# Loading the first half of x in two transfers and the adapters' second factor later

## The edit

The first half of x comes in two transfers of two token tiles, and each is turned when it has landed. The second factor is loaded behind x (on one queue) and behind the router weights (on the other), is turned after the first half's `adapter_in`, and is split into high and low apart from the first factor: its high part behind the second half of x on ScalarE, its low part behind `xa_lo` of the first half on VectorE. `adapter_out` waits for both parts. Six warm-up products run ahead of x instead of eight.

```diff
-    WARM = 8
+    WARM = 6
...
-            for t in range(NH):
-                tiles = slice(t * TPH, (t + 1) * TPH)
-                sp.dma_start(x_sb[:, tiles, :], x_tok[:, tiles, :]).then_inc(x_in[t], 16)
-                if t == 0:
-                    sp.dma_start(cond_a_sb[:], cond_a.rearrange("a r d -> (a r) d")).then_inc(cond_ab_in, 16)
-                    load_cond_b(sp, 1)
+            for q in range(2):
+                tiles = slice(2 * q, 2 * q + 2)
+                sp.dma_start(x_sb[:, tiles, :], x_tok[:, tiles, :]).then_inc(x_first_in[q], 16)
+            sp.dma_start(cond_a_sb[:], cond_a.rearrange("a r d -> (a r) d")).then_inc(cond_a_in, 16)
+            sp.dma_start(x_sb[:, TPH:NT, :], x_tok[:, TPH:NT, :]).then_inc(x_second_in, 16)
+            load_cond_b(sp, 1)
...
             act.dma_start(cond_w_sb[:], cond_w.rearrange("(k p) d -> p k d", p=P)).then_inc(cond_w_in, 16)
+            act.dma_start(router_sb[:], router_w).then_inc(router_in, 16)
             load_cond_b(act, 0)
-            act.dma_start(router_sb[:], router_w).then_inc(router_in, 16)
...
-            act.wait_ge(abT_ready, 1)
-            nc.scalar.activation(condT_hi[:, 0:4, :].rearrange("p b c -> p (b c)"), abT_ps[:, :],
-                                 ACT.Copy).then_inc(ab_hi_done, 1)
+            act.wait_ge(aT_ready, 1)
+            nc.scalar.activation(condT_hi[:, 0:KD, :].rearrange("p b c -> p (b c)"), aT_ps[:, 0:D],
+                                 ACT.Copy).then_inc(a_hi_done, 1)
             x_high(1)
+            act.wait_ge(bT_ready, 1)
+            nc.scalar.activation(condT_hi[:, KD:2 * KD, :].rearrange("p b c -> p (b c)"), bT_ps[:, 0:D],
+                                 ACT.Copy).then_inc(b_hi_done, 1)
...
                 dve.wait_ge(xa_hi_done, t + 1)
                 nc.vector.tensor_tensor(xa_lo[:], xa[:], xa_hi[:].bitcast(F32), ALU.subtract).then_inc(xa_lo_done, 1)
                 if t == 0:
+                    cond_low(slice(KD, 2 * KD), bT_ps[:, 0:D], b_hi_done, b_lo_done)
                     x_low(1)
...
+            for q in range(2):
+                pe.wait_ge(x_first_in[q], 16)
+                for k in range(KD):
+                    for j in (2 * q, 2 * q + 1):
+                        mm = transpose_x(0, k, j)
+                    if q:
+                        mm.then_inc(xT_ready, 1)
...
+            def transpose_b():
+
+                pe.wait_ge(cond_b_in, 16 * KD)
+                pe.wait_ge(w_lo_done, 1)
+                for o in range(KD):
+                    mm = nc.tensor.transpose(bT_ps[:, o * P:(o + 1) * P],
+                                             cond_b_sb[:, o, :, :].rearrange("p a r -> p (a r)"), ident[:])
+                mm.then_inc(bT_ready, 1)
...
                 pe.wait_ge(xa_hi_done, t + 1)
+                pe.wait_ge(b_hi_done, 1)
+                pe.wait_ge(b_lo_done, 1)
                 for o in range(KD):
                     product(h_ps[o][t][:, :], b_xa[o], ("hi hi", "lo hi"), first=False, last=False)
...
             weight_in(0, 0)
             transpose_router()
-            transpose_x(1)
+            transpose_second()
             adapter_in(0)
+            transpose_b()
             weight_in(0, 1)
             adapter_out(0)
             adapter_in(1)
```

More of the change, by code:

```diff
@@ L256, in adaln_moe_ffn @@
         up_ps = [ctx.enter_context(nc.psum_tensor(f"up_ps{t}", [P, HALF], F32)) for t in range(NH)]
-        wT_ps, abT_ps = gate_ps[0], gate_ps[1]
+        wT_ps, aT_ps, bT_ps = gate_ps[0], gate_ps[1], gate_ps[0]
         routerT_ps = up_ps[1]
@@ L273, in adaln_moe_ffn @@
         late_ps = [up_ps, gate_ps]
-        x_in = [sem(f"x_in{t}") for t in range(NH)]
+        x_first_in = [sem(f"x_first_in{q}") for q in range(2)]
+        x_second_in = sem("x_second_in")
         cond_w_in = sem("cond_w_in")
-        cond_ab_in = sem("cond_ab_in")
+        cond_a_in = sem("cond_a_in")
+        cond_b_in = sem("cond_b_in")
         router_in = sem("router_in")
@@ L286, in adaln_moe_ffn @@
         wT_ready = sem("wT_ready")
-        abT_ready = sem("abT_ready")
+        aT_ready = sem("aT_ready")
+        bT_ready = sem("bT_ready")
         routerT_ready = sem("routerT_ready")
@@ L291, in adaln_moe_ffn @@
         w_lo_done = sem("w_lo_done")
-        ab_hi_done = sem("ab_hi_done")
-        ab_lo_done = sem("ab_lo_done")
+        a_hi_done = sem("a_hi_done")
+        a_lo_done = sem("a_lo_done")
+        b_hi_done = sem("b_hi_done")
+        b_lo_done = sem("b_lo_done")
         x_hi_done = sem("x_hi_done")
@@ L419, in load_cond_b @@
             engine.dma_start(cond_b_sb[:, k, :, :],
-                             cond_b[:, k * P:(k + 1) * P, :].rearrange("a p r -> p a r")).then_inc(cond_ab_in, 16)
+                             cond_b[:, k * P:(k + 1) * P, :].rearrange("a p r -> p a r")).then_inc(cond_b_in, 16)
         block = ctx.enter_context(nc.Block())
@@ L844, in cond_low @@
                 dve.wait_ge(high, 1)
-                nc.vector.tensor_tensor(condT_lo[:, blocks, :].rearrange("p b c -> p (b c)"), ps[:, :],
+                nc.vector.tensor_tensor(condT_lo[:, blocks, :].rearrange("p b c -> p (b c)"), ps,
                                         condT_hi[:, blocks, :].rearrange("p b c -> p (b c)").bitcast(F32),
                                         ALU.subtract).then_inc(low, 1)
-            cond_low(slice(4, 8), wT_ps, w_hi_done, w_lo_done)
-            cond_low(slice(0, 4), abT_ps, ab_hi_done, ab_lo_done)
+            cond_low(slice(2 * KD, 4 * KD), wT_ps[:, :], w_hi_done, w_lo_done)
+            cond_low(slice(0, KD), aT_ps[:, 0:D], a_hi_done, a_lo_done)
             dve.wait_ge(routerT_ready, 1)
@@ L1236, in _, with transpose_x, transpose_second, transpose_a @@
                 nc.tensor.matmul(up_ps[1][:, 0:P], ident[:], ident[:], start=True, stop=True)
-            def transpose_x(t):
-                pe.wait_ge(x_in[t], 16)
+            def transpose_x(t, k, j):
+                return nc.tensor.transpose(acc[k][t][:, j * P:(j + 1) * P],
+                                           x_sb[:, t * TPH + j, k * P:(k + 1) * P], ident[:])
+            for q in range(2):
[5 more added lines that the diff above has]
+                        mm.then_inc(xT_ready, 1)
+            def transpose_second():
+                pe.wait_ge(x_second_in, 16)
                 for k in range(KD):
                     for j in range(TPH):
-                        mm = nc.tensor.transpose(acc[k][t][:, j * P:(j + 1) * P],
-                                                 x_sb[:, t * TPH + j, k * P:(k + 1) * P], ident[:])
+                        mm = transpose_x(1, k, j)
                     mm.then_inc(xT_ready, 1)
-            transpose_x(0)
+            def transpose_a():
+                pe.wait_ge(cond_a_in, 16)
+                for k in range(KD):
+                    mm = nc.tensor.transpose(aT_ps[:, k * P:(k + 1) * P], cond_a_sb[:, k * P:(k + 1) * P], ident[:])
+                mm.then_inc(aT_ready, 1)
+            def transpose_b():
[5 more added lines that the diff above has]
+                mm.then_inc(bT_ready, 1)
             pe.wait_ge(cond_w_in, 16)
@@ L1252, in _ @@
             mm.then_inc(wT_ready, 1)
[L1253 to L1259, removed]
+            transpose_a()
             def transpose_router():
@@ L1282, in adapter_in @@
                 a_x = [(*a_block(k), xT_hi[:, k, cols], xT_lo[:, k, cols]) for k in range(KD)]
-                pe.wait_ge(ab_hi_done, 1)
+                pe.wait_ge(a_hi_done, 1)
                 pe.wait_ge(x_hi_done, (t + 1) * KD)
@@ L1289, in adapter_in @@
                 product(xa_ps[t][:, :], a_x, ("hi lo",), first=False, last=False)
-                pe.wait_ge(ab_lo_done, 1)
+                pe.wait_ge(a_lo_done, 1)
                 product(xa_ps[t][:, :], a_x, ("lo hi",), first=False).then_inc(xa_ready, 1)
```

## The program it belongs to

```python
H = jnp.einsum('btd,od->bto', x, W)                  # W: 256 x 256
xa = jnp.einsum('btd,brd->btr', x, A[adapter_idx])   # A: 8 x 16 x 256, the first factor
delta = jnp.einsum('btr,bor->bto', xa, Bm[adapter_idx])   # Bm: 8 x 256 x 16, the second factor
h = H + delta * scalings[adapter_idx][:, None, None]
probs = softmax(h @ router_w.T)                      # 16 experts
top_vals, top_idx = top_k(probs, 4)                  # then made to sum to 1
y_e = (silu(h @ w_gate[e]) * (h @ w_up[e])) @ w_down[e]
shared = silu(h @ sh_gate) * (h @ sh_up) @ sh_down
out = x + sum_of_top_vals_times_y_e + sigmoid(h @ sh_gate_w) * shared
```

## The kernel as it stood

| What | Value |
| --- | --- |
| Median of 3 runs | 203.48 us (202.52 to 203.59) |
| The profiled execution's own time | 201.86 us |
| Its span, first to last instruction | 200.0 us |
| TensorE (PE) busy | 189.3 us, 95% |
| VectorE (DVE) busy | 138.7 us, 69% |
| ScalarE (ACT) busy | 105.5 us, 53% |
| GpSimd (POOL) busy | 91.7 us, 46% |
| Granted TensorE clock, mean | 0.994 of full speed |
| Moved by DMA | 37.42 MB, 187 GB/s |

### Its profile

One profiled execution on the slowest core, in us unless ns is written; L12 is line 12 of the kernel. 1 busy time (PEld: TensorE's weight loads), 2 busy tenths in 40 slices (PEclk: granted clock), 3 DMA queues, 4 the chain that ended last, 5 costly groups with the idle time before them and its releaser, 6 DMA issues.

```text
span 200.0 us, 4029 instructions
## 1 busy us (share of the span) xinstructions
PE 189.3 (95%) x1115; PEld 153.2 (77%) x1115; DVE 138.7 (69%) x402; ACT 105.5 (53%) x270; POOL 91.7 (46%) x117
## 2 busy tenths in 40 slices
PE   6899999999999989699999999999999999998990
PEld 6677779978888877477877787778777777777990
DVE  0467233687889988598998776646669756667684
ACT  2437668535264455687878775656545344534000
POOL 6000320153131097898898925777747554440000
PEclk9999999999999999999999999999999999999997
DMA  5999999999706978952123931445433122126992
GB/s 147 248 367 322 344 336 273 240 170 216 240 13 228 351 264 258 352 187 80 57 81 76 216 109 57 154 149 146 161 129 107 57 75 84 54 79 202 380 362 111
DMA packets 30656, 37.42 MB, mean 187 GB/s; under 512 B 4697, under 2 KB 26026, under 8 KB 30378
## 3 DMA queue, kind: packets, MB, share of 16 engines
q1 hardware_dynamic: 26130, 27.83, 46.8%
q0 software_dynamic: 3024, 8.98, 15.2%
q10 hardware_dynamic: 1480, 0.34, 0.8%
HBM read 22.97 MB, written 9.98 MB: 165 GB/s over the span
## 4 chain that ended last, share of the span: by engine, by line
PE 55%; SPq 16%; DMA 13%; DVE 8%; issue 4%; POOL 1%; ACT 1%; DVEq 1%; POOLq 0%
PE gate_ps L1484 27%; PE acc L1524 13%; DMA down_short<-in_L_ffn_w_down_dram 10%; SPq L445 10%; PE up_ps L1460 3%; DMA rows<-h_rows,slot_token 3%; DVE lane_hot L981 3%; PE acc L1494 2%; PE acc L1495 2%; SPq L449 2%; PE up_ps L1554 1%; DVE up_ps L919 1%; DVE inner_lo L926 1%; SPq L440 1%; PE gate_ps L1554 1%
## 5 line engine op out<-in xcount | busy, mean ns | idle before, releaser
L1484 PE MATMUL gate_ps<-routed_gu,hg 128*128 x188 | 63.4, 459 | 0.0
L1484 PEld LDWEIGHTS gate_ps<-routed_gu,hg 128*128 128x128 f32 x188 | 32.2, 190 | 10.0
L574 POOL DMA_INDIRECT picks<-y,slot_dest x28 | 28.6, 1022 | 24.0 <-DVE y L1137 21.6
L563 POOL DMA_INDIRECT rows<-h_rows,slot_token x32 | 31.8, 993 | 7.7 <-issue 6.8
L789 ACT ACTIVATE r_silu<-gate_ps 128x176 f32<-128x176 f32 x47 | 14.9, 318 | 28.8 <-PE gate_ps L1484 28.7
L1095 DVE TENSOR_TENSOR r_inner<-gate_ps,r_silu 128x112 f32<-128x112 f32 x47 | 12.8, 273 | 21.2 <-ACT r_silu L789 21.0
L1137 DVE SCALAR_TENSOR_TENSOR y<-acc,weights,y 128x256 f32 x47 | 22.5, 479 | 7.1 <-issue 3.4
L533 POOL TENSOR_TENSOR shared_gu_lo<-shared_gu,gu_hi 128x256 fp32r<-128x256 f32 x10 | 7.8, 802 | 39.6 <-ACT gu_hi L747 24.4
L727 ACT ACTIVATE hg<-hs 128x256 f32 x47 | 19.3, 411 | 2.8 <-ACT hs L708 0.7
L1105 DVE TENSOR_TENSOR innerT_lo<-acc,innerT_hi 128x256 fp32r<-128x256 f32 x47 | 19.4, 414 | 0.0
L796 ACT ACTIVATE innerT_hi<-acc 128x256 fp32r<-128x256 f32 x47 | 18.1, 385 | 1.1 <-PE acc L1495 1.1
(11 more groups left out here) (213 smaller groups left out, 437.2 us busy)
## 6 DMA issues: line engine op xcount, KB each, us to landing
picks<-zeros SPq DMA_DIRECT2D x1, 4096.0 KB, 13.9
pick_sb<-picks SPq DMA_DIRECT2D x7, 512.0 KB, 7.1
routed_gu<-in_L_ffn_w_gate_dram SPq DMA_DIRECT2D x8, 352.0 KB, 5.2
routed_gu<-in_L_ffn_w_up_dram SPq DMA_DIRECT2D x8, 352.0 KB, 6.0
down_short<-in_L_ffn_w_down_dram SPq DMA_DIRECT2D x2, 1024.0 KB, 20.4
y<-zeros SPq DMA_DIRECT2D x2, 1024.0 KB, 8.3
down_w<-in_L_ffn_w_down_dram SPq DMA_DIRECT2D x1, 1792.0 KB, 16.7
y<-zeros SPq DMA_DIRECT2D x12, 128.0 KB
```

The lines of the kernel that those rows point to most:

```text
L563: nc.gpsimd.indirect_dma_start(rows[:, t % ROWS, :], None, h_rows, bass.IndirectOffsetOnAxis(ap=slot_token[:, t:t + 1], axis=0)).then_inc( ...
L574: nc.gpsimd.indirect_dma_start(picks, bass.IndirectOffsetOnAxis(ap=slot_dest[:, t:t + 1], axis=0), y[:, t % RING, :], None).then_inc(sent[ ...
L1484: mm = nc.tensor.matmul(rgu_ps[b][:, 0:2 * I], hg[:, b, k, :], routed_gu[:, bass.ds(expert[v], 1), k, :].rearrange("p o c -> p (o c)"), st ...
```

## Timing with the edit

The edit cost 1.7% of the run time.

The kernel after takes 206.5 us (median of 4 runs, 206.05 to 206.68), the kernel before 203.0 us in the same comparison (4 runs, 202.51 to 203.59): a ratio of 1.0168, 95% interval 1.0128 to 1.0208. It is slower by 3.5 us, and the time lies outside the range of the prediction.

A forecast was written before the change was run, and what follows sets the result against it. TensorE was taken to set the pace of the first 16 us, with `xa` held near 12.95. About 1.1 us delay at `adapter_out`, 0.53 us of it slack, left some 0.5: 203.5 + 0.5 = 204.0 us, range 203.0 to 205.1.

The forecast's parts named there:

- The wait for the low part: At the first `adapter_out`: it waits for VectorE's low part behind `xa_lo`, starting at 15.4 to 15.5 us, 1.1 later than 14.36.
- four moved transposes: On TensorE ahead of the first `adapter_out`: they only fill the gap while it waits, with no other work to take.
- An earlier first product: Start of the kernel: x transposes begin on half the data, so the first product could start some 0.5 us earlier.
- The wait of 0.58 us for the second factor: On TensorE ahead of the first products: the change removes this 0.58 us wait.
- `xa` held by the adapter indices: On VectorE: `xa` needs `adapter_coef`, which hangs on indices awaited until 11.32 us, so it stays near 12.95 whatever TensorE gained.
- The slack at the down weights: Near 55 us: ScalarE idles 1.76 us until the weights land, VectorE 0.53 behind it; 0.53 of about 1.1 us is absorbed.
- The prediction's own way to a slower time: Down weights land later too, or VectorE's slack is missing: all 1.1 to 1.3 us comes through, 204.7 us; slower 0.30.

## Review

### Why the prediction was wrong

**The main cause.** The change makes the kernel 3.5 us slower because TensorE reaches the first product of the adapters' second factor (`adapter_out`) 3.78 us later, at 18.14 us instead of 14.36, and 3.67 us of that are still there at the first product of the routed experts. Three things add up in the traces. Adding two warm-up products to the kernel after left x as late, but TensorE at its upper clock level: `xa`, the adapters' projection of x ahead of `adapter_out`, started at 14.11 us, where the kernel before has 12.95 and the kernel after 15.58. So the late x costs 1.16 us and the lower clock level 1.47. From `xa` to `adapter_out` it takes 1.15 us more, because `adapter_out` now also waits for the low part of the second factor. No one of them alone is the result: with x in two transfers alone the kernel took 203.76 us and with the late second factor alone 204.38 (the kernel before beside them 203.46), with six warm-up products alone 203.63 (beside it 203.07). The division is read from traces, one execution of each kernel; with the two warm-up products put back the median was only 0.5 us lower (206.01), and with the low part made sooner 0.64 (205.86), with intervals that overlap that of the kernel after.

**The wait for the low part: right.** The prediction had `adapter_out` wait for a low part that VectorE makes behind the low part of `xa`, for 1.1 us. The step from `xa` to `adapter_out` went from 1.41 to 2.56 us, 1.15 more, in the kernel after, and to 2.56 or 2.57 in all three other kernels that keep that order. With the low part made ahead of `xa` instead, the step was 1.41 us again. The prediction spoke of four moved transposes; there are two. That they only fill the gap was right: TensorE still waits 1.05 us behind them.

**An earlier first product: wrong, and the largest miss.** The prediction let x begin on half the data and saw the first product some 0.5 us sooner, with nothing said on when the second transfer lands. The wait of 0.58 us for the second factor did go, but the product came 1.65 us later (10.23 against 8.58). The first piece landed 0.5 us sooner than the whole half did, at 5.1 us, but nothing can be made of x until both are turned (transposed), and the second landed at 7.5 us instead of 5.6. Between 2 and 4 us the queue that carries x moved 0.21 MB instead of 0.39 with 111 packets instead of 96. Two things take part: with x in two transfers alone the second piece was turned from 6.95 us on, with the late second factor alone the undivided half from 6.43, with both from 7.57, and with neither from 5.63. Why the later load of the second factor makes x later too was not tried. In the kernels with that load the second half of x is issued sooner, as the second factor no longer stands ahead of it (at 1.7 us instead of 2.2 with the first half in one transfer, at 2.2 instead of 3.0 with two); whether this is the reason is not shown. Whether it is the shorter rows or the second transfer as such that slows the divided load stays open too: with 4 KB rows, cut by partitions, x was still late, but its packets also began later there.

**The clock: not in the sum.** The prediction had no term for TensorE's clock, nor for the two warm-up products fewer. In all three kernels with x late in two transfers and six warm-up products TensorE ran its first products at half pace until about 12 us. In the kernel after the clock's first rise stands at 12.36 us, and the first products are 1.02 and 0.85 us apart from pair to pair instead of 0.54 and 0.47. In the kernel whose second factor is turned and split into its parts ahead of `xa`, it had risen at 5.08 us and was at 0.50 (1.2 GHz) again from 8.50 to 11.90, behind a wait of 2.04 us for x. The Trainium skill describes this second case on the page "TensorE: Matmul & The Clock Gate", section "HAM oscillation — how this bites in real kernels": waits for data between products let the clock fall back, and the next products run slow. That trace agrees, with its first products 1.02 and 0.86 us apart; in the kernel after the clock had not yet risen, and its first four transposes of x took 1.12 us where that trace has 0.68. What decides it stays open. With eight warm-up products and x as late, the pace was full; with six and x early, it was full as well; but with eight and the undivided half at 6.4 us the rise came only at 9.78 us, and the eight transposes of x took 1.97 us instead of 1.52. Each is one execution.

**`xa` held by the adapter indices: wrong.** The prediction fixed `xa` near 12.95 us because of its coefficient, which would have hidden delays ahead of it as it hid gains. (Eight small operations, not seven, make that coefficient behind the indices.) In the kernel after the coefficient is made at 14.39 us, and `xa` waits 0.88 us longer for TensorE's product, until 15.58. What was late ahead of it is late behind it.

**The slack at the down weights: worth nothing.** The prediction took 0.53 us off the delay, because VectorE idled so long behind ScalarE, which waited 1.76 us for the down weights. Both waits are gone in the kernel after, but from the first `adapter_out` to the first routed product it takes 65.0 to 65.2 us in all eight kernels, early or late: nothing is absorbed on that stretch. TensorE carries the lateness, and it was busy all 16 us from 54 to 70 us in the kernel before and after, so VectorE's idle time was no slack of the whole. The prediction's own way to a slower time, with nothing absorbed there, came true in that; its 204.7 us fell short because it passed on 1.1 to 1.3 us and not 3.78.

### What to carry to other kernels

A transfer cut in two brings its first piece sooner and can bring its last one later; when the next step needs both, read the landing of the last piece before counting on the first. A load moved back also moves back the work that hangs on it: put each small conversion where its engine waits anyway (here VectorE ahead of `xa`, 0.88 us), and not behind the operation that the next product is waiting for. Warm-up work that covered one landing need not cover a later one, and one trace does not settle it: the clock rose anywhere between 4.56 and 12.36 us in the eight traces here.

### What the runs showed of the hardware that was not expected

Between 2 and 4 us the queue of x started packets at about the same rate in the kernel before, with rows of 4 KB, and after, with rows of 2 KB (96 and 111), at 204 and 128 GB/s for all queues together.

In the kernel with the second factor split ahead TensorE fell from the upper to the lower clock level at 8.50 us, in the midst of work (it turned x from 7.71 and W from 8.20 us on), behind its wait for x. In the kernel after, the granted clock reads 1.00 in a stretch ahead of the first clock record, at 12.36 us: the distance between products (1.02 us a pair instead of 0.54) tells the level there, not that column.

Loading 128 KB of small rows later, behind x, did not bring x sooner in the one trace that shows it: undivided, it was turned from 6.43 us on, instead of 5.63 and 5.80 in the two with those rows ahead.
